# Gate spread over 128 rows, more constant products, twelve tile addresses at once, and a new call order, in an adaLN block with routed experts

## The diff under test

The constant products are half as wide, and there are seven, two and one of them in place of four. The tile with the gates has 128 partitions, of which 120 hold zeros, and the spread multiplies all of them. The fields of a row change places. SyncE loads twelve late addresses before its first late transfer and stays twelve ahead. The lists of calls of all engines except SyncE are put in a new order; the parts below are those at the start and at the turn to the routed experts.

```diff
-BASE, XS, GB, ID = 0, D, 2 * D, 3 * D
+XS, GB, ID, BASE = 0, D, 2 * D, 2 * D + 1
...
-        grow = sb("grow", [B, 3 * D])
+        grow = sb("grow", [P, 3 * D])
...
             sp.wait_ge(visits_ready, 1)
-            ahead = 4
-            rows_at = load_rows_at(NE, NE + ahead)
+            ahead = 12
+            rows_at = load_rows_at(NE, NE + 6) + load_rows_at(NE + 6, NE + ahead)
...
-            nc.gpsimd.memset(fill[:, 0:ID], 0.0).then_inc(const_step, 1)
+            nc.gpsimd.memset(fill[:, 0:ID], 0.0)
+            nc.gpsimd.memset(fill[:, BASE:ROW], 0.0).then_inc(const_step, 1)
...
             rstd1_of(1)
+            weights(0)
             first_bias()
-            weights(0)
...
             ga_out(1)
+            h_out(1)
             q_out(0)
...
         @block.vector
         def _(dve):
+
+            nc.vector.memset(grow[:], 0.0).then_inc(zero_ready, 1)
...
             var1(0)
+            norm1(0)
             clamp(0)
-            norm1(0)
+            stats1(1)
             clamp(1)
-            stats1(1)
+            moments1(1)
             clamp(2)
+            var1(1)
+            clamp(3)
             modulation_out(0)
-            clamp(3)
+            decays(0)
             modulation_out(1)
-            moments1(1)
-            decays(0)
-            var1(1)
             decays(1)
+            norm1(1)
             stats1(2)
...
+            late(7)
             act_out(0)
-            late(7)
-            act_out(1)
             late(8)
             late(9)
+            act_out(1)
             late(10)
-            act_out(2)
...
-                    nc.tensor.matmul(bank[4][:, 0:2 * P], onef[:, 0:P], onef[:], start=True, stop=True)
+                    nc.tensor.matmul(bank[4][:, 0:P], onef[:, 0:P], onef[:, 0:P], start=True, stop=True)
...
-                                            ident[0:B, 4 * h + b:4 * h + b + 1].to_broadcast([B, P]), grow[:, 0:D],
+                                            ident[:, 4 * h + b:4 * h + b + 1].to_broadcast([P, P]), grow[:, 0:D],
...
-            busy(4)
+            busy(7)
             gate_logits()
             merge()
             t1(0)
             modulation(0)
             modulation(1)
+            busy(2)
             spread(0)
             spread(1)
+            t1(1)
             project(0)
+            busy(1)
             scores(0)
-            t1(1)
-            attend(0)
             project(1)
             t1(2)
+            attend(0)
...
             turned(0, h2_read=8)
+            gate_up(0)
             turned(1)
-            gate_up(0)
             turned(2)
             gate_up(1)
+            down_out(0)
...
             turned(5)
             down_out(3)
+            gate_up(5)
             turned(6)
-            gate_up(5)
             turned(7)
             down_out(4)
+            gate_up(6)
             turned(8)
-            gate_up(6)
+            down_out(5)
+            turned(9)
             gate_up(7)
```

More of the change, by code:

```diff
@@ L214, in adaln_block @@
         clamp_step, grow_ready, spread_done = sem("clamp_step"), sem("grow_ready"), sem("spread_done")
+        zero_ready = sem("zero_ready")
         ga_ready, gabo_ready = sem("ga_ready"), sem("gabo_ready")
@@ L264, in _ @@
             sp.wait_ge(grow_ready, 2)
-            sp.dma_start(gate_rows.rearrange("h b d -> b h d"), grow[:, D:3 * D].rearrange("b (h d) -> b h d", h=2)
+            sp.dma_start(gate_rows.rearrange("h b d -> b h d"), grow[0:B, D:3 * D].rearrange("b (h d) -> b h d", h=2)
                          ).then_inc(grow_out, 16)
@@ L400, in out_rows_of @@
             def out_rows_of(v):
-                at = win[:, v, ID:ROW].bitcast(I32)
+                at = win[:, v, ID:BASE].bitcast(I32)
                 if v >= NE:
@@ L412, in _ @@
             rstd1_of(1)
+            weights(0)
             first_bias()
-            weights(0)
+            weights(1)
+            rstd1_of(2)
             residual(0)
-            rstd1_of(2)
+            weights(2)
             residual(1)
-            weights(1)
-            weights(2)
             weights(3)
+            rstd1_of(4)
+            residual(2)
             weights(4)
+            residual(3)
+            rstd(0)
             weights(5)
[L423 to L426, removed]
+            residual(4)
             rstd1_of(6)
-            residual(4)
+            residual(5)
+            rstd(1)
             weights(6)
-            rstd(1)
-            residual(5)
+            rstd(2)
             weights(7)
-            rstd(2)
             residual(6)
             rstd(3)
+            residual(7)
             rows(0)
-            residual(7)
             rows(1)
@@ L615, in _ @@
             vo_out(0)
-            h_out(1)
             q_out(1)
@@ L626, in _ @@
             vo_out(2)
-            h2_out(0)
+            h_out(4)
             q_out(3)
@@ L631, in _ @@
             vo_out(3)
+            h2_out(0)
+            q_out(4)
+            gate_out(4)
+            gate2_out(4)
+            vo_out(4)
             shared_silu(0)
-            h_out(4)
+            h2_out(1)
             score_out(0)
@@ L644, in _ @@
             score_out(1)
+            h_out(5)
             score2_out(1)
@@ L651, in _ @@
             gate2_out(5)
+            h2_out(3)
             vo_out(5)
-            h2_out(3)
+            h_out(6)
             score_out(2)
             score2_out(2)
+            shared_silu(3)
             xs_out(2)
-            shared_silu(3)
-            h_out(6)
             score_out(3)
+            q_out(6)
             score2_out(3)
-            xs_out(3)
-            q_out(6)
             gate_out(6)
             h2_out(4)
+            xs_out(3)
             gate2_out(6)
@@ L668, in _ @@
             h_out(7)
+            h2_out(5)
             score_out(4)
+            q_out(7)
             score2_out(4)
-            q_out(7)
+            gate_out(7)
             xs_out(4)
-            gate_out(7)
-            h2_out(5)
             gate2_out(7)
@@ L682, in _ @@
             shared_silu(6)
-            h2_out(7)
             score_out(6)
             score2_out(6)
+            h2_out(7)
             xs_out(6)
+            weights_out(0)
+            score_out(7)
             shared_silu(7)
-            weights_out(0)
+            score2_out(7)
             weights_out(1)
-            score_out(7)
+            xs_out(7)
             weights_out(2)
-            score2_out(7)
             weights_out(3)
-            xs_out(7)
             xt_out(0)
+            silu_out(0)
             xt_out(1)
-            silu_out(0)
+            weights_out(4)
             xt_out(2)
-            weights_out(4)
             silu_out(1)
+            weights_out(5)
             xt_out(3)
@@ L703, in _ @@
             xt_out(4)
-            weights_out(5)
             weights_out(6)
+            silu_out(3)
             weights_out(7)
-            silu_out(3)
             silu_out(4)
@@ L710, in _ @@
             xt_out(5)
+            silu_out(5)
             xt_out(6)
-            silu_out(5)
             xt_out(7)
             weights_out(9)
+            silu_out(6)
             xt_out(8)
-            silu_out(6)
             weights_out(10)
+            xt_out(9)
             silu_out(7)
-            xt_out(9)
             xt_out(10)
             weights_out(11)
+            silu_out(8)
+            weights_out(12)
             xt_out(11)
-            silu_out(8)
+            silu_out(9)
+            weights_out(13)
             xt_out(12)
-            weights_out(12)
-            silu_out(9)
+            silu_out(10)
             xt_out(13)
-            weights_out(13)
-            silu_out(10)
+            weights_out(14)
+            silu_out(11)
             xt_out(14)
-            weights_out(14)
-            xt_out(15)
-            silu_out(11)
             weights_out(15)
             silu_out(12)
+            xt_out(15)
+            weights_out(16)
+            silu_out(13)
             xt_out(16)
-            weights_out(16)
-            xt_out(17)
-            silu_out(13)
             weights_out(17)
             silu_out(14)
-            xt_out(18)
+            xt_out(17)
             weights_out(18)
             silu_out(15)
+            weights_out(19)
+            xt_out(18)
+            silu_out(16)
             xt_out(19)
-            weights_out(19)
-            silu_out(16)
-            xt_out(20)
             weights_out(20)
             silu_out(17)
-            xt_out(21)
+            xt_out(20)
             weights_out(21)
             silu_out(18)
-            xt_out(22)
+            xt_out(21)
             weights_out(22)
             silu_out(19)
+            xt_out(22)
             silu_out(20)
@@ L795, in clamp @@
                     dve.wait_ge(clamp_step, 2)
-                    nc.vector.scalar_tensor_tensor(out=grow[:, 0:2 * D], in0=abs_r[:], scalar=0.5, in1=sign_r[:],
+                    dve.wait_ge(zero_ready, 1)
```

(246 more changed lines are left out.)

14 lines of the change are left out of this document (2 added, 12 removed).

## What the kernel has to compute

```python
mod = (silu(c) @ wmod).reshape(B, 6, 1, -1)
sa, ca, ga, sb, cb, gb = (mod[:, k] for k in range(6))
ga = (2 * (ga >= 0) - 1) * maximum(abs(ga), 0.25)      # gb in the same way
h = layernorm(x) * (1 + ca) + sa
x = x + ga * attention(h)       # linear attention: S = decay * S + gk gv^T, out = q S, then Wo, bo
h = layernorm(x) * (1 + cb) + sb
top = argmax(h @ gate_w.T);  score = sigmoid(max(h @ gate_w.T))
ffn(h, e) = (silu(h @ wg[e].T) * (h @ wu[e].T)) @ wd[e].T
x = x + gb * (ffn(h, shared) + ffn(h * score, top))
```

## The kernel as it stood

| what | value |
|---|---|
| time, median of 3 runs | 115.32 us |
| the profiled execution's own time | 114.83 us |
| its span | 113.0 us |
| TensorE busy (matmul) | 98.6 us, 87% |
| VectorE busy | 78.5 us, 69% |
| ScalarE busy | 61.2 us, 54% |
| GpSimd busy | 63.4 us, 56% |
| mean granted TensorE clock | 0.946 |
| chain that ended last | TensorE 68%, DMA 12%, VectorE 4%, issue 4%, SyncE's queue 3% |

### One profiled run, no edit

The page is one execution under the profiler, slowest core; times in us unless marked ns, Lnnn a source line. Parts: engine busy times, 40 slices in busy tenths (PEclk is TensorE's granted clock), DMA queues, the critical chain, the costliest instruction groups (busy, mean ns, idle before and its releaser), DMA issues.

```text
span 113.0 us, 2643 instructions
## 1 busy us (share of the span) xinstructions
PE 98.6 (87%) x683; PEld 89.0 (79%) x683; DVE 78.5 (69%) x359; ACT 61.2 (54%) x174; POOL 63.4 (56%) x103
## 2 busy tenths in 40 slices
PE   5979998999999999999899659798799999999500
PEld 4469876998988999899879549687789999999400
DVE  0399769889889879699998973565456476667700
ACT  1424358777673877377336923665557866752100
POOL 7825993993227473852663471036607746766760
PEclk9995579999999999999999985999999999999996
DMA  2995769999941230330123594068889801101100
GB/s 62 199 300 165 210 235 283 365 310 420 406 200 70 76 137 5 140 128 12 70 76 140 146 312 173 0 171 266 265 219 280 260 9 34 46 24 33 46 1 0
DMA packets 11878, 17.78 MB, mean 157 GB/s; under 512 B 1529, under 2 KB 9996, under 8 KB 11608
## 3 DMA queue, kind: packets, MB, share of 16 engines
q1 hardware_dynamic: 9736, 13.20, 36.6%
q0 software_dynamic: 1760, 4.21, 10.3%
q10 hardware_dynamic: 368, 0.20, 1.3%
HBM read 10.77 MB, written 6.25 MB: 151 GB/s over the span
## 4 chain that ended last, share of the span: by engine, by line
PE 68%; DMA 12%; DVE 4%; issue 4%; SPq 3%; ACT 2%; POOLq 1%; POOL 1%
PE bank L1521 17%; PE bank L1543 7%; DMA win<-table 7%; PE bank L1494 5%; PE bank L1481 5%; PE bank L1473 5%; PE bank L1380 4%; PE bank L1385 4%; DMA mods<-modin 3%; PE bank L1398 3%; PE bank L1345 3%; PE bank L1437 3%; PE bank L1509 2%; DMA table<-pay,pos 2%; PE bank L1411 2%
## 5 line engine op out<-in xcount | busy, mean ns | idle before, releaser
L1521 PE MATMUL bank<-xt,w_now 128*128 128x128 f32 x184 | 25.9, 288 | 0.0
L1521 PEld LDWEIGHTS bank<-xt,w_now 128*128 128x128 f32 x184 | 23.7, 202 | 0.3 <-issue 0.2
L389 POOL DMA_INDIRECT table<-pay,pos x16 | 16.1, 1008 | 13.1 <-DVE pos L931 8.9
L406 POOL DMA_INDIRECT out<-yg,number x18 | 17.7, 983 | 10.2 <-issue 5.2
L1045 DVE TENSOR_TENSOR acte<-bank,sge 128x256 f32<-128x256 f32 x23 | 9.7, 423 | 13.3 <-ACT sge L605 8.4
L1543 PE MATMUL bank<-wdn,acte 128*128 x92 | 14.6, 282 | 1.9 <-DVE outside L1038 0.8
L605 ACT ACTIVATE sge<-bank 128x256 f32<-128x256 f32 x23 | 8.9, 385 | 12.9 <-PE bank L1521 12.9
L590 ACT COPY w_now<-wgu 128x512 f32 x23 | 14.2, 624 | 1.3 <-issue 1.0
L1543 PEld LDWEIGHTS bank<-wdn,acte 128*128 128x128 f32 x92 | 12.1, 191 | 2.9 <-issue 2.7
L406 POOL DMA_INDIRECT out<-yg,win x5 | 4.9, 987 | 8.5 <-DVE yg L1062 6.8
L1494 PE MATMUL bank<-wdn,acts 128*128 128x128 f32 x64 | 8.8, 281 | 0.8 <-DVE acts L939 0.5
(11 more groups left out here) (168 smaller groups left out, 226.1 us busy)
## 6 DMA issues: line engine op xcount, KB each, us to landing
win<-table SPq DMA_DIRECT2D x23, 192.5 KB, 3.0
wgu<-w_gu SPq DMA_DIRECT2D x1, 2048.0 KB, 14.3
table<-fill SPq DMA_DIRECT2D x1, 1540.0 KB, 9.8
pay<-gb_all SPq DMA_DIRECT2D x2, 512.0 KB, 4.7
wdn<-w_down SPq DMA_DIRECT2D x1, 1024.0 KB, 15.1
x_all<-x SPq DMA_DIRECT2D x3, 256.0 KB, 5.9
gb_all<-gate_rows SPq DMA_DIRECT2D x1, 512.0 KB, 3.9
gabo<-gate_rows SPq DMA_DIRECT2D x1, 512.0 KB, 4.7
```

The source lines that it names most:

```text
L389: nc.gpsimd.indirect_dma_start(table, bass.IndirectOffsetOnAxis(pos[:, t:t + 1], 0), pay[:, t, lo:hi], None, element_offset=lo).then_inc(s ...
L406: nc.gpsimd.indirect_dma_start(out_rows, bass.IndirectOffsetOnAxis(at, 0), yg[:, v, :], None, bounds_check=NT * P - 1, oob_is_err=False).t ...
L1521: done = nc.tensor.matmul(bank[1 + v % 2][:, n * P:(n + 1) * P], w_now[k][:, n * P:(n + 1) * P], xt[:, k * P:(k + 1) * P], start=True, sto ...
```

## Forecast, written ahead of the run

TensorE was taken as the limit for most of the span, with slack at the start and the turn to the routed experts: 115.3 - 1.5 - 2.5 = 111.3 us, range 109.0 to 114.0.

## On the chip

The kernel now needs 4.1% less time.

| | median | all runs |
|---|---|---|
| before | 115.29 us | 114.02 to 116.23 (4 runs) |
| changed | 111.0 us | 109.07 to 112.43 (4 runs) |

The ratio is 0.9587, with a 95% interval of 0.9512 to 0.9662; the forecast was 111.3 us, in the range of 109.0 to 114.0. The profiled execution of the changed kernel took 112.43 us; what is typical is read from the experiments too.

A forecast was written before the change was run, and what follows sets the result against it.

The forecast's parts named there:

- The start, 1.5 us: Half-clock start, 8.4 to 15.5 us: 128 rows and extra products keep the clock up; 1.5 us counted of 3.4.
- The spread would take about 1.8 us: Gate spread at the start: its sixteen passes, 3.53 us before, would take about 1.8 us with the clock kept up.
- That TensorE would next wait for VectorE: At the start, VectorE must still deliver normalised tiles and first masked scores, so only 1.5 of 3.4 us counted.
- The turn, 2.5 us: Turn to the routed experts: earlier addresses, twelve loads and an unqueued first expert product save 2.5 us.
- Transfers were to follow every 0.38 us: Late window transfers, with twelve addresses loaded at once: one every 0.38 us instead of every 0.62 us or more.
- The first transfer was to start about 1 us earlier: First late window transfer: about 1 us earlier than at 73.13 us, with addresses about 2.5 us earlier.
- The estimate of 2.6 us for twelve loads: Late address loads at the turn: twelve at once should take about 2.6 us, where four take 0.88 us.
- The window that TensorE waits for was to leave some 2 us earlier: Late window issued at 75.55 us before, 4.06 us in flight: its transfer leaves some 2 us earlier.
- The reordered samples counted as zero: The reordered middle of the kernel, where TensorE is full: counted as zero gain.

## Afterwards

### Why the prediction was right, and where it was not

The time was right: 111.3 us forecast, 111.0 measured against 115.29. The main cause is the gate spread with 128 rows in place of 8, behind which TensorE runs at 2.4 GHz where it ran at 1.2: the changed kernel with 8 rows again and the old products of ones took 114.19 us, and with the old products but 128 rows 110.89. The second cause is the new turn to the routed experts (VectorE's address steps ahead of its first activation products, the first expert product ahead of the second window, and a new order in the later parts of the engines' lists; twelve addresses came with it). It shortens its stage by 2.4 us in the traces, but the times show it less surely: the kernel before with the turn alone took 113.8 us against 115.66 by the medians, and the fastest runs were alike. That the sum came so near is partly luck: the start was counted too small and the turn, by the times, too large. Several steps were off.

- **The start, 1.5 us: right in kind, too small, and the credit was shared wrongly.** The prediction gave it to rows and added products together. In the changed kernel the products are worth nothing (110.89 us without them, 111.0 with them). The rows are worth 3.3 us there by the medians (114.19 to 110.89), 2.2 by the fastest runs (112.45 to 110.29), and, with the products, 1.9 us in the order of before (113.68 against 115.56); in that order the products were never left out, so their part in it is open. With 8 rows the projection behind the spread took 1.22 us in two traces and 1.06 in a third; with 128 rows it took 0.60 us in five of six traces and 0.86 in the sixth.
- **"The spread would take about 1.8 us" did not hold in the changed kernel.** It took 3.33 us there and 3.63 us without the products; only in the order of before did it run in 1.95 and 2.01 us. The gain came from the work behind the spread, which found the clock up.
- **That TensorE would next wait for VectorE: seen, but not in the changed kernel's own trace.** The statistics of the second sample now stand ahead of the gates and waited 1.62 us for their data, so the gates were ready at 9.67 us instead of 8.32. The spread began at 10.13 us instead of 8.37 because TensorE, at half clock, was still at the added products. In three other traces with the new order of the start it did wait for the gates, 0.47 to 0.83 us. With rows and products in the old order the first masked scores came at 13.06 us, in the changed kernel at 15.82: at the start the new order gave up part of what the rows won.
- **The turn, 2.5 us: near by the traces, too large by the times.** From the last attention sum to the last activation product the new turn takes 2.4 us less, 48.0 us against 50.4 on average of six and three traces. By the medians it is 1.9 us alone (113.8 against 115.66), and 1.6 us on top of rows and products (112.05 against 113.68, each measured in its own series).
- **Two reasons inside it failed.** Transfers were to follow every 0.38 us with twelve addresses loaded: a load of 0.28 us still stood behind each of the first, which started at 71.77, 72.59 and 74.43 us, and with four addresses the kernel took 110.29 us, no more. The first transfer was to start about 1 us earlier; it started 1.36 us earlier (71.77 against 73.13 us), but the addresses came 3.6 us earlier, and most of that went into the twelve loads and a last wait of 0.2 us for the last scatter, which landed at 71.62 us. In four other traces with twelve addresses the loads themselves, 2.6 to 3.0 us, ended last; in the changed kernel with four addresses it was the scatter. The estimate of 2.6 us for twelve loads was good.
- **The window that TensorE waits for was to leave some 2 us earlier.** It left 1.1 us earlier (74.43 against 75.55) and landed 2.5 us earlier, as it was 2.70 us in flight and not 4.06; it was now the third late window, before the fourth. The shorter flight was not in the prediction.
- **What else the turn gained.** The first expert product no longer stands behind the second window: it starts at 65.79 us where it started at 66.92, and takes 1.13 us where it took 2.05. The granted clock from 66 to 70 us is 1.00 where it was 0.59. The prediction did not read that half clock from the profile before. It is not the turn's alone: it was 0.69 with the turn alone and 1.00 with the turn put back.
- **The reordered samples counted as zero: as far as the times tell.** With rows, products and turn in the old order of start and samples the kernel took 112.05 us (109.76 to 112.92), within the spread of the changed one (109.07 to 112.43). In the traces it is two parts against each other: from the first masked scores to the last attention sum the new order takes 38.2 to 38.9 us against 39.6 to 39.9, but with 128 rows those first scores come 1.7 to 2.8 us later than in the old one. No run has the order of the start without that of the samples, and none changes the fields of a row alone.

What stays open: the changed kernel with the turn put back took 110.4 us by the median of five runs, no more than the changed one, though its trace has 49.86 us in the stage that the new turn shortens to 48.0. With some 3 us between runs of one kernel and four or five runs each, the exact shares of the two causes are not settled. That the turn makes the kernel faster rests on the traces and the medians; the fastest runs with the turn alone were no faster than the fastest before (112.49 and 112.8 us).

### What to carry to other kernels

The spread is sixteen passes with 8 rows and with 128, and here TensorE ran at twice the clock behind the full one, so the full form is worth a try where a start runs at half clock. Read the clock from the durations of known passes beside the recorded clock. Before a chain of address loads is changed, ask which wait ends last: here a last scatter and the twelve loads ended within 0.2 us of each other, and loading twelve in place of four won nothing. A step that is moved ahead brings its own waits along: the statistics of the second sample, put ahead of the gates, made the gates wait for that sample's data.

### What the runs showed of the hardware

- TensorE started every traced execution at half speed: the first constant products took 0.24 us for 128 columns (fourteen in 3.36 us), later ones 0.11, in the changed kernel's trace. The Trainium skill (TensorE: Matmul & The Clock Gate, section "What's actually happening") says that "the default state is throttled, and activity releases the throttle"; the traces agree as to the start.
- In all three traces with 8 rows in the spread the engine was still at half speed behind it, until 15.5 to 17.2 us, though it was busy nearly all the time (in the kernel before, all of the 7.1 us from 8.4 to 15.5 us); in all six with 128 rows it was at full speed by 14.1 us at the latest. This tells what it did before the clock rose, not why.
- The start differs between executions: the 128-row spread took 1.95 and 2.01 us in the two traces with the old order and 3.3 to 3.7 us in the four with the new one. Two of these four (the changed kernel, and the turn put back) had not come to full speed ahead of the spread: two passes of 128 columns took 0.69 us at 6.6 and 7.1 us. The other two (four addresses, and without the products) had, with 0.44 us at 6.3 us; they then waited 0.8 us for the gates and ran the spread at half speed, and their first masked scores came at 15.16 and 14.90 us, against 15.82 and 15.70. Runs of the changed kernel lie between 109.07 and 112.43 us. That the start makes this spread of times is a guess; only one execution of each kernel was traced.
